# Regrouping items in a two-layer transformer kernel on eight cores: ternary pieces, q sums, value weights, eight-bit weights and normalisations

**Trace summary.** One profiled execution on the slowest core, in us unless ns is written; L12 is line 12 of the kernel. 1 busy time (PEld: TensorE's weight loads), 2 busy tenths in 40 slices (PEclk: granted clock), 3 DMA queues, 4 the chain that ended last, 5 costly groups with the idle time before them and its releaser, 6 DMA issues.

```text
span 2483.6 us, 34508 instructions; the slowest of 8 cores (2450.8 to 2483.6 us)
## 1 busy us (share of the span) xinstructions
PE 2288.5 (92%) x11454; PEld 968.4 (39%) x11454; DVE 1558.9 (63%) x2447; ACT 1285.4 (52%) x1947; POOL 21.8 (1%) x33
## 2 busy tenths in 40 slices
PE   5888799989799988999999988898989989999999
PEld 1333344444344433544444422332332234444444
DVE  4588666687556678585958556464432257667683
ACT  4866445423375556262625224567788855445360
POOL 1000000000000000000000000000000000000000
PEclk9999899999899999999999989899999999999999
DMA  9466752758320021000302340111030040000000
GB/s 218 112 193 190 133 119 72 213 142 202 68 28 1 1 68 57 17 35 1 68 34 35 80 94 1 44 68 35 1 103 1 1 136 1 34 1 35 1 35 34
DMA packets 83960, 168.40 MB, mean 68 GB/s; under 512 B 5200, under 2 KB 32080, under 8 KB 83792
## 3 DMA queue, kind: packets, MB, share of 16 engines
q1 hardware_dynamic: 64080, 139.79, 18.5%
q0 software_dynamic: 19712, 26.41, 7.3%
HBM read 165.34 MB, written 27.26 MB: 78 GB/s over the span
## 4 chain that ended last, share of the span: by engine, by line
PE 74%; DVE 8%; ACT 6%; DMA 6%; issue 5%; DVEq 0%; ACTq 0%; SPq 0%; POOL 0%; POOLq 0%
PE ps L1331 18%; PE ps L1305 17%; PE ps L621 4%; PE ps L1590 4%; PE ps L490 4%; PE ps L1747 3%; PE ps L1763 3%; PE ps L1625 2%; PE ps L1769 2%; PE ps L1009 2%; PE ps L1587 2%; PE ps L1057 2%; ACT p L1825 2%; PE ps L965 2%; PE ps L633 1%
## 5 line engine op out<-in xcount | busy, mean ns | idle before, releaser
L1331 PE MATMUL ps<-h,wpr 128*128 128x512 bf16 x2048 | 449.4, 380 | 0.0
L1825 ACT ACTIVATE p<-ps,neg 128x1024 bf16<-128x1024 f32 (+1 forms) x320 | 295.5, 983 | 91.2 <-PE ps L1747 90.5
L1331 PEld LDWEIGHTS ps<-h,wpr 128*128 128x128 fp8e4 x2048 | 200.7, 98 | 242.4 <-issue 1.9
L1305 PE MATMUL ps<-u,wfcB 128*128 128x512 bf16 x1024 | 224.2, 381 | 5.2 <-ACT h L1363 5.2
L1305 PE MATMUL ps<-u,wfcA 128*128 128x512 bf16 x1024 | 224.3, 380 | 3.9 <-DMA wfcA<-wfcq 3.9
L1363 ACT ACTIVATE h<-ps 128x512 bf16<-128x512 f32 x256 | 152.4, 595 | 115.7 <-PE ps L1305 104.0
L621 PE MATMUL ps<-h,cn 128*128 128x512 bf16 x768 | 177.6, 388 | 16.3 <-ACT h L694 15.7
L1414 DVE TENSOR_TENSOR acc<-acc,h 128x512 f32<-128x512 f32 x248 | 171.1, 690 | 30.0 <-ACT h L1363 10.9
L1464 DVE SCALAR_TENSOR_TENSOR ft<-fmean,negc,ps 128x512 f32<-128x512 f32 x64 | 47.8, 748 | 212.3 <-PE ps L1331 187.5
L1419 DVE TENSOR_TENSOR acc<-acc,hsq 128x512 f32<-128x512 f32 x248 | 171.1, 690 | 0.7 <-issue 0.7
L1366 ACT ACTIVATE hsq<-h 128x512 bf16<-128x512 bf16 x256 | 161.2, 630 | 14.0 <-DVE acc L1419 6.0
(11 more groups left out here) (272 smaller groups left out, 3227.2 us busy)
## 6 DMA issues: line engine op xcount, KB each, us to landing
qaA<-wprT SPq DMA_DIRECT2D x32, 512.0 KB, 8.9
qaD<-wfcT SPq DMA_DIRECT2D x32, 512.0 KB, 9.1
qs<-wfcT SPq DMA_DIRECT2D x32, 512.0 KB, 5.2
qs<-wprT SPq DMA_DIRECT2D x32, 512.0 KB, 5.6
x<-xs_a SPq DMA_DIRECT2D x7, 2048.0 KB, 10.0
x<-xT SPq DMA_DIRECT2D x4, 2048.0 KB, 17.1
wpr<-wprq SPq DMA_DIRECT2D x2, 4096.0 KB, 16.5
xs_a<-x SPq DMA_DIRECT2D x4, 2048.0 KB, 7.3
```

Of the source, the lines that this page charges most:

```text
L1305: i = T.matmul(self.bank(self.fbank(call, t, m)), self.wfc(m)[:, c, :], sb["u"][:, self.fu(call, t), c, :], start=(c == 0), stop=(c == 7))
L1331: i = T.matmul(self.bank(self.fbank(call, t, 32 + m)), sb["wpr"][:, c, m * 128:m * 128 + 128], self.hx(c), start=(c == 0), stop=(c == 31))
L1825: S.activation(sb["p1"][:, i % 4, :, c0:], src[:, :, c0:], AF.Exp, bias=sb["neg1"][:, t, p:p + 1], scale=0.125).then_inc(*s["p1"].up(i))
```

**Old kernel.**

| | before |
|---|---|
| time of the kernel, three runs | 2470.02, 2604.63, 2608.45 us (median 2604.63) |
| time of the profiled execution | 2485.01 us |
| its span, slowest core / all cores | 2483.6 us / 2450.8 to 2483.6 us |
| granted clock of the cores | 0.978 to 0.985 |
| PE busy | 2288.5 us (92%) |
| DVE busy | 1558.9 us (63%) |
| ACT busy | 1285.4 us (52%) |
| DMA | 168.40 MB, mean 68 GB/s |

**Computes.**

```
x = x + 0.5*twist_ffn(layernorm(x))       # layer 0: 3 cycles of a gated "twist", the gate a 4-layer gelu net
x = x + attention(layernorm(x))           # one head of 1024, causal, Wq Wk Wv Wo
x = x + 0.5*twist_ffn(layernorm(x))
x = x + 0.5*ternary_ffn(x)                # layer 1: W_fc, W_proj quantised to {-1,0,1} by their mean |W|
x = x + attention16(x, rope)              # 16 heads of 64, causal, biases
x = x + 0.5*ternary_ffn(x)

ternary_ffn(x): h = layernorm(gelu(x @ Q(W_fc).T)) * ln_w + ln_b;  return h @ Q(W_proj).T
Q(W) = sign(W) * min(round(|W| / mean|W|), 1)
```

**Modification.** It moves work and loosens waits; no arithmetic is added or left out.

- Ternary pieces: of the twelve ahead of the last tile's masks, ten stay; one each is placed after evictions 2 and 5 of the tile before.
- The last norm matmul of each query tile (`pe_qn(t, 7)`) follows its product at once, not behind a score or the column sums.
- Sums of |W|: those of ACT go behind the second and third layer and, two of them, to the end of a cycle part; those of DVE are spread anew.
- The product of the value weights begins at slot 2 and ends at slot 13, with some slots doubled.
- `wfcA` is loaded in two parts, six of its eight blocks without the wait for the first product's last tile.
- The first ternary product's banks 18 to 20 wait for the activation that frees each, not for the last of all.
- Normalisations in the second attention: the second moment's eight matmuls become two items (`LB`, `LD`), the subtraction of the mean gets apart from the variance, and the last product its own item (`LE`); their steps are set anew.

```diff
--- before.py
+++ after.py
@@ -459,8 +459,9 @@
             Q.wait_ge(*s["l1"].ge("a", 79))
             Q.dma_start(sb["x"][:, 3], self.tile("xT", 3)).then_inc(*s["xre"].dma())
         else:
+            Q.dma_start(sb["wfcA"][:, 2:8], self.wsrc("wfcq")[:, 2:8, 0:2048]).then_inc(*s["fw"].dma("a", 0))
             Q.wait_ge(*s["l1"].ge("b", 63))
-            Q.dma_start(sb["wfcA"], self.wsrc("wfcq")[:, :, 0:2048]).then_inc(*s["fw"].dma("a"))
+            Q.dma_start(sb["wfcA"][:, 0:2], self.wsrc("wfcq")[:, 0:2, 0:2048]).then_inc(*s["fw"].dma("a"))
             Q.wait_ge(*s["xup"].ge("b", 2))
             Q.dma_start(sb["wfcB"], self.wsrc("wfcq")[:, :, 2048:4096]).then_inc(*s["fwB"].dma("a"))
 
@@ -505,11 +506,16 @@
                          sb["wo0"][:, c, g % 2 * 512:g % 2 * 512 + 512], start=(c == 0), stop=(c == 7))
         i.then_inc(*s["l1"].up("a", n))
 
+    def late(self, g):
+
+        return ((), (), (0,), (1,), (2,), (3, 4), (5, 6), (7,), (8,), (9,), (10, 11), (12, 13), (14,), (15,), (), ())[g]
+
     def pe_fill(self, call, t, g):
         if t < 3:
             self.pe_l1(call, t + 1, g)
         elif call == "a":
-            self.pe_wvo(g)
+            for n in self.late(g):
+                self.pe_wvo(n)
         else:
             self.pe_fc("a", 0, g)
 
@@ -680,7 +686,7 @@
         for t in range(4):
             for k in range(3):
                 y = 3 * t + k
-                q = [4 * y + (j + 1) % 4 for j in range(4)] if call == "a" and y < 8 else []
+                q = [4 * y + j for j in range(4)] if call == "a" and y < 8 else []
                 if y:
                     S.wait_ge(*s["l2"].ge(call, y - 1, 3))
                 Y = sb[f"Y{t % 2}" + call]
@@ -694,8 +700,6 @@
                     S.activation(sb["h1"][:, c, :], src, AF.Gelu, bias=sb["cn_b1"][:, c:c + 1]).then_inc(*s["h1"].up(call, y, c))
                 if y == 0:
                     self.act_gsum(call, 3, sb["qsq"])
-                for n in q[3:4]:
-                    self.act_q(n)
                 f1 = call == "b" and t == 3
                 if f1 and k:
                     self.act_fc("a", 0, 5 * k - 1)
@@ -735,7 +739,7 @@
                 if call == "b" and t == 3:
                     for g in range(5 * k + 2, 5 * k + (4 if k < 2 else 6)):
                         self.act_fc("a", 0, g)
-                for n in q[2:3]:
+                for n in q[2:4]:
                     self.act_q(n)
 
     def dve_nu(self, call, t):
@@ -748,6 +752,13 @@
         V.tensor_scalar(nu[:, 2:4, :], u[:, 0:2, :], -1.0, None, ALU.mult).then_inc(*s["nu"].up(call, t))
 
     def dve_ev(self, call, t, g):
+        if call == "a" and t == 4:
+            for n in self.late(g):
+                self.dve_evn(call, t, n)
+        else:
+            self.dve_evn(call, t, g)
+
+    def dve_evn(self, call, t, g):
         s, V, sb = self.s, self.V, self.sb
         n = 16 * t + g
         if n >= 64 and call == "b":
@@ -821,7 +832,7 @@
                     V.tensor_reduce(sb["qt"][:, 0:1], sb["qaccD"], AX.X, ALU.add).then_inc(*s["qsum"].up(0))
                     V.wait_ge(*s["qsa"].ge(31))
                     V.tensor_reduce(sb["qt"][:, 1:2], sb["qaccA"], AX.X, ALU.add).then_inc(*s["qsum"].up())
-                nq = ((0, 0, 2), (2, 2, 2), (2, 2, 0))[k] if call == "a" and t < 3 else (0, 0, 0)
+                nq = ((0, 1, 3), (1, 1, 2), (2, 2, 0))[k] if call == "a" and t < 3 else (0, 0, 0)
                 for _ in range(min(nq[0], 32 - qn)):
                     self.dve_q(qn)
                     qn += 1
@@ -967,6 +978,7 @@
             r += 1
             if m:
                 self.pe_qn(t, m - 1)
+        self.pe_qn(t, 7)
         return r
 
     def pe_qn(self, t, m):
@@ -1029,8 +1041,6 @@
                     i = T.matmul(self.bank(n % 3, c0), sb["u"][:, kb // 4, c, kb % 4 * 128:kb % 4 * 128 + 128], sb["Qp"][:, c, c0:],
                                  start=(c == 0), stop=(c == 7))
                 i.then_inc(*s["sc"].up(n))
-                if n == 0:
-                    self.pe_qn(0, 7)
                 n += 1
             if t < 3:
                 r = self.pe_q(t + 1, r)
@@ -1046,8 +1056,6 @@
                 c0 = max(0, j) * 128
                 i = T.matmul(self.bank(6, c0), sb["ones1"], sb["P"][:, kb, c0:], start=(kb == 0), stop=(kb == nk - 1))
             i.then_inc(*s["sm"].up(t))
-            if t < 3:
-                self.pe_qn(t + 1, 7)
             if t == 3:
                 self.ln_mean(("b", 0), sb["u"][:, 0], 7)
             for m in range(8):
@@ -1199,7 +1207,7 @@
         r = 56
         for t in range(4):
             n0 = 2 * t * (t + 1)
-            pieces((0, 6, 9, 12)[t])
+            pieces((0, 6, 9, 10)[t])
             for j in range(4):
                 V.wait_ge(*s["exp"].ge(n0 + 4 * t + j))
                 p = sb["P"][:, 4 * t + j, 128 * j:128 * j + 128]
@@ -1219,6 +1227,8 @@
                 V.tensor_tensor(sb["pt"][:, m % 2], self.bank(3 + r % 3), sb["rv"], ALU.mult).then_inc(*s["pvt"].up(t, m))
                 r += 1
                 own(V.tensor_tensor(x[:, t, m, :], x[:, t, m, :], sb["pt"][:, m % 2], ALU.add), s["pvt"]).then_inc(*s["radd"].up(t, m))
+                if t == 2 and m in (2, 5):
+                    pieces(1)
                 if t == 3:
                     k = m // 3
                     if m in (1, 4):
@@ -1289,7 +1299,8 @@
             elif m < 16:
                 T.wait_ge(*s["h"].ge("a", 0, m - 3))
             elif m < 22:
-                T.wait_ge(*s["h"].ge("a", 0, 15))
+                if m in (18, 19, 20):
+                    T.wait_ge(*s["h"].ge("a", 0, (14, 15, 13)[m - 18]))
                 T.wait_ge(*s["tz"].ge("b", 11))
             else:
                 T.wait_ge(*s["h"].ge("a", 0, m - 6))
@@ -1518,26 +1529,25 @@
                 done += k
 
         def norm(t, *at):
-            for i, kind in zip(at, ("LK", "LA", "LB", "LC")):
+            for i, kind in zip(at, ("LK", "LA", "LB", "LD", "LC", "LE")):
                 todo[i].append((kind, t))
 
         spread(self.qkv_items(1), 0, 27)
-        norm(2, 22, 28, 30, 31)
+        norm(2, 22, 26, 28, 33, 34, 40)
         spread(self.wo_items(0, True) + self.qkv_items(2), 36, 94)
-        norm(3, 84, 94, 96, 98)
-        spread(self.qkv_items(3), 100, 187)
+        norm(3, 84, 94, 96, 99, 100, 104)
+        spread(self.qkv_items(3), 105, 187)
         spread(self.wo_items(1) + self.wo_items(2), 194, 308)
-        norm(4, 300, 308, 310, 312)
+        norm(4, 300, 308, 310, 311, 312, 313)
         return steps, todo
 
     def first_items(self):
+        at = {(21, 0): ("LK",), (8, 1): ("LA",), (10, 1): ("LB",), (11, 1): ("LD",), (13, 1): ("LC", "LE")}
         out = []
         for _, it in self.qkv_items(0):
             out.append(it)
-            if it[0] == "P" and it[3] == 1 and it[2] in (9, 11, 14):
-                if it[2] == 9:
-                    out.append(("LK", 1))
-                out.append((("LA", "LB", "LC")[(9, 11, 14).index(it[2])], 1))
+            if it[0] == "P":
+                out += [(kind, 1) for kind in at.get(it[2:], ())]
         return out
 
     def pbank(self, t, i):
@@ -1570,9 +1580,17 @@
         if kind == "LA":
             self.pe_bank(self.lbank(t))
             self.ln_mean(self.lkey(t), self.uq(t), self.lbank(t))
-        elif kind == "LB":
-            self.ln_e2(self.lkey(t), self.lbank(t))
-            self.bf[self.lbank(t)] = ("lnvar", self.lkey(t))
+        elif kind in ("LB", "LD"):
+            key, b = self.lkey(t), self.lbank(t)
+            T.wait_ge(*s["lnmu"].ge(key, 1))
+            for c in range(4) if kind == "LB" else range(4, 8):
+                if c % 2 == 0:
+                    T.wait_ge(*s["lnsq"].ge(key, c // 2))
+                i = T.matmul(self.bank(b), sb["onesd"], sb["sq"][:, c // 2 % 2, c % 2, :], start=(c == 0), stop=(c == 7))
+                if c % 2:
+                    i.then_inc(*(s["lnE2"].up(key) if c == 7 else s["lnsqf"].up(key, c // 2)))
+            if kind == "LD":
+                self.bf[b] = ("lnvar", key)
         elif kind == "P":
             i, half = it[2:]
             b = self.pbank(t, i)
@@ -1666,8 +1684,14 @@
                 V.wait_ge(*(s["wog"].ge(0, 7) if t == 3 else s["kg"].ge(0 if t == 2 else 3, 15)))
             self.ln_cast(self.lkey(t), sb["x"][:, 0], self.uq(t))
         elif kind == "LB":
-            self.ln_dve1(self.lkey(t), self.uq(t), self.lbank(t))
-        elif kind == "LC":
+            key = self.lkey(t)
+            V.wait_ge(*s["lnmu"].ge(key, 1))
+            V.tensor_tensor(self.uq(t), self.uq(t), bc8(sb["mub"]), ALU.subtract).then_inc(*s["lnsub"].up(key))
+        elif kind == "LD":
+            key = self.lkey(t)
+            V.wait_ge(*s["lnE2"].ge(key))
+            V.tensor_tensor(sb["var"], self.bank(self.lbank(t)), sb["var"], ALU.subtract).then_inc(*s["lnvar"].up(key))
+        elif kind == "LE":
             self.ln_dve2(self.lkey(t), self.uq(t))
```

**Predicted.** The matrix engine, 92% busy, was taken as the bound, its waits as the possible gain. 8 + 5 + 7 + 6 - 4 = 22 us, taken as 18 off 2470 us: predicted 2452 us, range 2434 to 2476.

**Effect.** Run time went down by 1.5%.

| | before | after |
|---|---|---|
| time, median of five runs | 2564.84 us | 2437.00 us |
| lowest time | 2470.02 us | 2428.89 us |
| time ratio after / before | | 0.9849, 95% interval 0.9836 to 0.9863 |
| span, slowest core / all cores | 2483.6 / 2450.8 to 2483.6 us | 2427.7 / 2412.1 to 2427.7 us |
| granted clock of the cores | 0.978 to 0.985 | 0.982 to 0.991 |

The medians hold runs in which one die was disturbed; the ratio leaves those out. It means 37 us (0.0151 of 2470; 34 to 40 by the interval). The profile of before (2485.01 us) lies 15 us above the lowest time of its kernel, that of after (2429.09 us) at it, so the two profiles differ by more than the change.

A forecast was written before the change was run, and what follows sets the result against it.

The forecast's parts named there:

- Ternary pieces: Ahead of the last masks: two of the vector engine's twelve pieces go into the earlier eviction loop, about 8 us back.
- last norm matmul: Second attention: following its query product at once, it waits for the square, perhaps 1 us in each of four tiles: 4 us lost.
- Sums of |W|: The regrouped q sums were held to be worth about nothing, since their engines idle there.
- Normalisations: Second attention: waits for sq 6.8 us, for u 3.3 and 3.1; finer items and larger gaps take about half: 6 us.
- Value weights: Their product, begun two slots later, no longer waits 8.5 us for its DMA; two fills then missing elsewhere: 5 us back.
- mask wait of 10.8 us: The column sums' wait for the last masks, before which the vector engine has twelve pieces to write; 10.8 us.
- Eight-bit weights: The wait for wfcA, 3.9 us, goes; the wait for h, 5.2 us, shrinks by each bank's own release: together 7 us.

**Why the prediction was wrong.**

The change saved 37 us (ratio 0.9849) where 18 were forecast; the median of 2437.0 us lay in the stated range, but 37 us off the base of 2470 are 2433 us, just below its lower end, and the size of the gain was out by a factor of two. The main cause of the gain is the normalisations of the second attention. With them alone put back the kernel took 0.9913 of the time before, so they are worth 16 us by the times, and 19 us of that stage by the profiles. With the sums of |W| worth about 5, some 16 us are left to the ternary pieces, the last norm matmul and the value weights, none of which was put back alone; their shares are read from profiles only.

- **Normalisations: 6 us forecast, 16 to 19 measured. This is the step that failed.** It took waits for the squares (sq) and for the normalised tile (u) of 13.2 us, and half of them as gain. Three things were wrong with it. The waits did not halve but nearly vanished (on core 0 13.4 to 1.9 us). The costliest single wait bears another name: with the old steps the vector engine stood idle 3.88 and 1.58 us inside the norm and multiplied for 2.29, the eviction of the attention's sums (ob) queued behind it, and the matrix engine waited 4.20 us for that; such waits were 5.7 us in all before and 0.4 after. And the stall took the clock with it: in this stage the cores' time at 1.2 GHz fell from 37.5 to 20.5 us (medians), and half of the difference, 8.5 us, is what a matrix engine that is always wanted gets back at most. Waits for exponentials grew by 4 us (20.9 to 24.7) and gave a part away. All the matrix engine's waits in the stage together fell from 64.7 to 51.3 us (medians of the cores); these 13.4 and the 8.5 of clock are 22, beside 20.8 measured.
- **What in the norms it was.** The diff both spreads the items over more steps and divides them. With the new steps and undivided items the ratio was 0.9846, so the new steps are what pays; the division is worth 4 to 6 us of the stage in the profile and nothing that the times show. With one tile's norm back at its old steps 5.7 us were lost at that place, and the 4.20 us wait for ob was there again. What the steps change there is what stands behind the norm in the vector engine's queue, not how long that engine idles: with new steps and undivided items it stood 6.59 us for the inverse root, and the waits for ob were 0.4 us in the whole stage. For the 5.4 us ahead of the first score and the 6.4 us at scores 80 to 192 this is not shown.
- **Sums of |W|: nothing forecast, about 5 us measured.** "Their engines idle there" was a share of busy time read as room. ACT waited 18.5 us for the DMA of its pieces, between the first and the second layer of a tile's cycle, with that cycle's activations queued behind; moved, 1.7 us. With both engines' sums back the ratio was 0.9869; with ACT's alone 0.9842, so ACT's order alone does not carry it; whether the vector engine's alone would was not tried. Of the 15.5 us between the profiles up to the first attention, some 4.5 had nothing to do with the code: with the old order of sums the same product started that much earlier than in the profile of before.
- **Value weights: 5 us forecast, 3 to 6 in the profiles** (67.0 us from the tenth second-layer product to the first attention before, 64.5 after, 61.2 with the sums back). The DMA wait only halved, 8.4 to 4.3 us on core 0, as what came ahead of it had become shorter too. It was not tried alone.
- **Ternary pieces and the last norm matmul: 8 less 4 forecast, 4.4 us measured for that block between the two profiles.** That this fits is luck. In the profile of after, four cores ran at a granted clock of 0.81 for 19 to 21 us of the block; six other profiles, of kernels that differ from the changed one only elsewhere, have it at 319.5 to 322.7 us, against 328.6 in the one profile of before and 324.2 in that of after, so the gain is nearer 6 to 9 us. And its terms were others. The price of the last norm matmul was right: its waits rose from 0.6 to 4.7 us on every core. But the mask wait of 10.8 us was that of the slowest core; the median of the eight was 4.1 (now nothing), so these two cancel. The rest is clock: what its lower levels take from this block (time times one less the level, median of the cores) fell from 9.4 to 3.5 us. It was not tried alone.
- **Eight-bit weights: 7 us forecast, none measured in the median of the cores.** 627.5, 627.9 and, with this part alone put back, 628.0 us for the stretch around it. The waits were real, but the path there runs through DVE's last update of x (4.42 us), for which ACT stands 11.70 us; the matrix engine waits for ACT whenever it comes. Where the load came late, on one core in each of the two profiles without the early load (waits of 3.6 and 3.9 us), the stretch was 3 to 4 us longer than the median; both times it was the slowest core.

In these profiles 128x512 matmuls in a row start 427 ns apart at a granted clock of 0.5 and 216 ns apart at 1.0, so time at the lower level is worth half. The Trainium skill, TensorE: Matmul & The Clock Gate, Terms, prices time at a lowered clock as that time multiplied by one less the ratio of the pulses let through: half of it, at 1.2 GHz. This trace agrees: with the norms back 25 us at a granted clock of 0.66 held scores that the changed kernel got through 8 us sooner, of which 5 are that half (8.5 against 3.5 us) and the rest the stall.

The Trainium skill, PSUM — Partial Sum Buffer, Engine vs sequencer instructions, calls the queues of ScalarE and VectorE strict FIFO. The trace agrees: evictions that were ready stood behind a multiplication whose input was not, and for which the vector engine idled 1.58 us.

**What to carry to other kernels.**

When a row says that the matrix engine waits for an eviction, look at what stood ahead of that eviction in its engine's queue: the cause is often an item of another chain that waited inside. Then place the links of that chain where no such eviction is due behind them: here the steps alone were worth some 15 us of a stage and dividing the items 4 to 6, though in the run with undivided items the vector engine idled longer inside the chain than with the old steps (7.1 us against 5.9). Compare a profile with others of the same code before reading a few us from it, and a wait on the slowest core with the same wait on the others. Price a stall as its length plus what the clock loses behind it, and check of every wait that is to go which other engine's chain ends just behind it.

**What the runs showed of the hardware.**

In the changed kernel's profile the cores of one die (0 to 3) ran at a granted clock of 0.81 for 49 to 51 us in all, in pieces of 4.5 to 8 us between 120 and 601 us, a level between 1.2 and 2.4 GHz at which 128x512 matmuls start 263 ns apart; the other die's cores did not, nor did any core in the profile of before. Of the six other profiles one shows it, on two cores for 7.3 us. One such piece, core 0:

```profile
494.00:501.00 7.00, 6.91 (x39) 3.90 (x39) 5.88 (x6) 3.01 (x6) 0.00 (x0) 0.81 0.86 256
```

Elsewhere all eight cores at once kept a granted clock of 1.00 with the matrix engine busy 99.5% of 100 us or more, as these two stretches of core 0 show:

```profile
1100.00:1200.00 100.00, 99.47 (x455) 45.35 (x464) 71.61 (x123) 46.64 (x73) 0.90 (x1) 1.00 0.20 43
1200.00:1300.00 100.00, 99.53 (x456) 45.34 (x464) 68.63 (x113) 41.57 (x64) 0.88 (x1) 1.00 0.20 43
```

Unexpected too was how far the same code differs between executions where all cores load at once: the tenth second-layer product started anywhere from 267.4 to 283.1 us on the eight cores before, while the stretch of 628 us behind the first attention repeats to within 1 us in all eight profiles (medians of the cores, 627.5 to 628.4).
